# A convolution and state-space block: raw transposes for every pair, the residual on VectorE, and a new order of second pass, scan and out products

## What was changed

Pairs 1 to 7 now do what only pair 0 did: VectorE transposes the raw input ahead of the norm, and ScalarE's norm of `x_in` into `xn` is gone. The norm's scale and shift come in at the residual, which moves from GpSimd (an add) to VectorE (two operations, the second on one column); it stands between the products of units 2 and 4. On TensorE, `dct2` follows `state`, and `out_product` of the pair before follows the first two `diff`. On VectorE the state scan goes between the two halves of `y_norm`, and `dct_out` ahead of units 0 and 1. On ScalarE `out_sum` moves behind the exponentials of units 0 and 1. The wait of `state_y` for `out_sum` is split in halves.

```diff
 # GpSimd
-            def residual(m, p):
-                pool.wait_ge(dct_ready, m + 1)
-                x1_new = x1[m % 3]
-                nc.gpsimd.tensor_tensor(x1_new[:, :], x_in[p][:, :], x1_new[:, :], ALU.add).then_inc(x1_ready, 1)
...
-                residual(n + 1, 1 - p)
 # VectorE
+            def dct1(m, p, k):
+
+                dve.wait_ge(x_loaded[p], 16 * (k + 1))
+                dve.wait_ge(dct1_done, m)
                 nc.vector.transpose(wt[:, :].rearrange("p (v h) -> p v h", v=SIDE),
+                                    x_in[p][:, :].rearrange("p (h v) -> p v h", v=SIDE)).then_inc(wt_ready, 1)
+
+            def residual(m, p):
+
+                x1_new = x1[m % 3]
+                dve.wait_ge(dct_ready, m + 1)
+                dve.wait_ge(nb_ready, 2 * m + 1)
+                nc.vector.scalar_tensor_tensor(x1_new[:, :], x1_new[:, :], gs[0][:, 2:3], x_in[p][:, :],
                                                ALU.mult, ALU.add).then_inc(x1_scaled, 1)
+                dve.wait_ge(x1_scaled, m + 1)
+                nc.vector.scalar_tensor_tensor(x1_new[:, 0:1], gs[0][:, 3:4], float(SIDE), x1_new[:, 0:1],
                                                ALU.mult, ALU.add).then_inc(x1_ready, 1)
...
                 norm1_stats(m, mp, mk)
+                dct1(m, mp, mk)
                 norm_var(m, 0)
                 norm_shift(m, 0)
                 if later(n, 2):
                     out_gated(n - 2, p, k - 1)
-                dct1(m)
                 turn(n)
                 cb(n)
                 x_decayed(n)
                 dct2(m)
                 if later(n):
                     y_norm(n - 1, 0)
+                state(n)
+                if later(n):
                     y_norm(n - 1, 1)
-                state(n)
+                dct_out(m)
                 main(n, range(0, 2))
-                dct_out(m)
                 if later(n):
                     out_mean(n - 1)
                 state_y(n)
                 if later(n):
                     out_relu(n - 1)
-                main(n, range(2, 5))
+                main(n, range(2, 3))
+                residual(m, mp)
+                main(n, range(3, 5))
                 norm2_stats(m)
...
             y_norm(PAIRS - 2, 0)
+            state(PAIRS - 1)
             y_norm(PAIRS - 2, 1)
-            state(PAIRS - 1)
 # ScalarE
-            def norm1(m, p):
-                act.wait_ge(nb_ready, 2 * m + 1)
-                nc.scalar.activation(xn[:, :], x_in[p][:, :], ACT.Identity, scale=gs[0][:, 2:3], bias=gs[0][:, 3:4])\
-                    .then_inc(xn_ready, 1)
...
                 direct(n, 0)
-                norm1(m, mp)
                 xbc_silu(n, 1)
...
                 cb(n)
+                decay_exp(n, 0)
+                main(n, range(0, 2))
                 if later(n):
                     out_sum(n - 1)
-                decay_exp(n, 0)
-                main(n, range(0, 2))
                 decay_exp(n, 1)
 # TensorE
-                elif later(n):
-                    pe.wait_ge(o_ready, 2 * n)
-                for s in range(2):
+                for s in range(2):
+                    if later(n) and n < PAIRS - 1:
+                        pe.wait_ge(o_ready, 2 * n - 1 + s)
...
                 state(n)
-                if later(n):
-                    out_product(n - 1, 1 - p)
+                dct2(m)
                 decay_to(n, 0)
                 diff(n, 0)
                 diff(n, 1)
-                dct2(m)
+                if later(n):
+                    out_product(n - 1, 1 - p)
                 decay_to(n, 1)
                 state_y(n)
```

More of the change, by code:

```diff
@@ L114, in build @@
         x1 = [sb(f"x1_{i}", [P, LEN]) for i in range(3)]
-        xn = sb("xn", [P, LEN])
         wt = sb("wt", [P, LEN])
@@ L189, in build @@
             sem(n) for n in ("bn_part", "mv_ready", "gstat", "ve_done", "var_ready", "rstd_ready", "nb_ready"))
-        xn_ready, wt_ready, dct1_done, ht_ready, dct2_done, dct_ready, x1_ready = (
-            sem(n) for n in ("xn_ready", "wt_ready", "dct1_done", "ht_ready", "dct2_done", "dct_ready", "x1_ready"))
+        wt_ready, dct1_done, ht_ready, dct2_done, dct_ready, x1_ready = (
+            sem(n) for n in ("wt_ready", "dct1_done", "ht_ready", "dct2_done", "dct_ready", "x1_ready"))
         u_ready, uu_loaded = sem("u_ready"), sem("uu_loaded")
@@ L443, in norm1_stats @@
                 norm_stats(m, 0, x_in[p][:, :])
-            def dct1_raw():
-                dve.wait_ge(x_loaded[0], 16)
+            def dct1(m, p, k):
+                dve.wait_ge(x_loaded[p], 16 * (k + 1))
+                dve.wait_ge(dct1_done, m)
                 nc.vector.transpose(wt[:, :].rearrange("p (v h) -> p v h", v=SIDE),
[L449 to L455, removed]
+                                    x_in[p][:, :].rearrange("p (h v) -> p v h", v=SIDE)).then_inc(wt_ready, 1)
[4 more added lines that the diff above has]
+                nc.vector.scalar_tensor_tensor(x1_new[:, :], x1_new[:, :], gs[0][:, 2:3], x_in[p][:, :],
                                                ALU.mult, ALU.add).then_inc(x1_scaled, 1)
-                dve.wait_ge(x1_scaled, 1)
-                nc.vector.scalar_tensor_tensor(x1[0][:, 0:1], gs[0][:, 3:4], float(SIDE), x1[0][:, 0:1],
+                dve.wait_ge(x1_scaled, m + 1)
+                nc.vector.scalar_tensor_tensor(x1_new[:, 0:1], gs[0][:, 3:4], float(SIDE), x1_new[:, 0:1],
                                                ALU.mult, ALU.add).then_inc(x1_ready, 1)
[L461 to L465, removed]
             def dct2(m):
@@ L683, in step @@
                 parts(m)
-            dct1_raw()
+            dct1(0, 0, 0)
             norm1_stats(0, 0, 0)
@@ L691, in _ @@
             dct_out(0)
-            residual_raw()
+            residual(0, 0)
             norm2_stats(0)
```

## The program it belongs to

```python
x = x + _L0_conv_ref(_gn(x))          # group norm (pairs of channels), 2-D DCT of each 32x32 plane
x = x + _L1_conv_ref(_gn(x), ...)     # group norm, then a Mamba-2 block over the 1024 tokens
# _L0: y = einsum('bchw,vw->bchv', x, Wx); out = einsum('bchv,kh->bckv', y, Wy)
# _L1: zxbcdt = u @ in_proj_w.T -> z0, x0, z, xBC, dt
#      dt = softplus(dt + dt_bias); xBC = silu(causal 4-tap conv(xBC)); xs, B, C = split(xBC)
#      h = h * exp(dt * A) + dt * x_t * B_t; y_t = h . C_t      (4 heads of 16, state 32)
#      y = (y + D * xs) * silu(z); y = y * rsqrt(mean(y*y) + eps) * norm_w
#      out = concat(silu(z0) * x0, y) @ out_proj_w.T
#      out *= sigmoid(relu(mean(out) @ se_w1.T + se_b1) @ se_w2.T + se_b2)
# x: (16, 64, 32, 32) float32
```

## Baseline

| | |
|---|---|
| median of 3 runs | 392.23 us (389.66 to 393.92) |
| profiled execution | 392.18 us, span 390.3 us |
| TensorE busy, share of the span | 336.9 us, 86% |
| VectorE | 280.9 us, 72% |
| ScalarE | 238.1 us, 61% |
| GpSimd | 117.7 us, 30% |
| chain that ended last, by engine | PE 70%, DVE 16%, ACT 6%, issue 3%, POOL 2% |

### Its profile

One profiled execution on the slowest core, in us unless ns is written; L12 is line 12 of the kernel. 1 busy time (PEld: TensorE's weight loads), 2 busy tenths in 40 slices (PEclk: granted clock), 3 DMA queues, 4 the chain that ended last, 5 costly groups with the idle time before them and its releaser, 6 DMA issues.

```text
span 390.3 us, 7211 instructions
## 1 busy us (share of the span) xinstructions
PE 336.9 (86%) x2752; PEld 193.6 (50%) x2752; DVE 280.9 (72%) x547; ACT 238.1 (61%) x393; POOL 117.7 (30%) x124
## 2 busy tenths in 40 slices
PE   3459978999899989999899989999899989969751
PEld 1124754565555655465545654475446454556410
DVE  3645767858887877788786888787886788475552
ACT  1025566675865676675866676686767576665621
POOL 3400247012720346012810354022700263032400
PEclk9999999999999999999999999999999999997956
DMA  8963122312060224213061225113121304020211
GB/s 280 197 154 97 44 54 56 110 34 64 2 164 13 84 55 101 75 29 113 5 158 27 71 55 138 39 49 89 39 73 31 92 30 107 20 77 2 54 56 55
DMA packets 24946, 29.19 MB, mean 75 GB/s; under 512 B 19024, under 2 KB 19024, under 8 KB 24912
## 3 DMA queue, kind: packets, MB, share of 16 engines
q1 hardware_dynamic: 24912, 28.73, 28.5%
HBM read 8.67 MB, written 4.19 MB: 33 GB/s over the span
## 4 chain that ended last, share of the span: by engine, by line
PE 70%; DVE 16%; ACT 6%; issue 3%; POOL 2%; DMA 1%; DVEq 0%; POOLq 0%
PE fa L965 8%; PE bb L1001 7%; PE fa L966 7%; PE ba L1090 6%; DVE ystack L617 5%; PE fa L930 4%; PE fa L924 4%; DVE gmat L597 4%; PE ba L1028 4%; PE ba L1098 4%; PE fa L955 4%; PE bb L1064 3%; DVE stats L405 2%; PE fa L947 2%; PE bb L947 2%
## 5 line engine op out<-in xcount | busy, mean ns | idle before, releaser
L597 DVE TENSOR_TENSOR gmat<-bb,cbs 128x512 f32<-128x512 f32 x64 | 42.1, 681 | 23.1 <-ACT bb L804 23.1
L365 POOL TENSOR_TENSOR gmat<-gmat,cbs 128x512 f32<-128x512 f32 x32 | 40.8, 1274 | 27.2 <-ACT gmat L804 27.2
L1090 PE MATMUL ba<-gmat,xdt 128*32 128x128 f32 x1024 | 40.6, 282 | 8.0 <-POOL gmat L365 5.0
L325 POOL TENSOR_TENSOR gs<-gs,mhalf 128x1 f32<-128x1 f32 x16 | 8.8, 550 | 105.4 <-DVE gs L416 105.4
L804 ACT ACTIVATE bb<-bb 128x512 f32<-128x512 f32 x64 | 35.0, 575 | 6.3 <-PE bb L1064 6.2
L1090 PEld LDWEIGHTS ba<-gmat,xdt 128*32 128x32 f32 x1024 | 25.3, 110 | 25.0 <-issue 25.0
L965 PE MATMUL fa<-uu,conv_w 128*128 128x512 f32 x64 | 34.1, 614 | 0.0
L1001 PEld LDWEIGHTS bb<-ct,xbc 128*128 128x128 f32 x256 | 30.4, 192 | 6.9 <-issue 6.7
L1001 PE MATMUL bb<-ct,xbc 128*128 128x128 f32 x256 | 31.7, 277 | 1.4 <-ACT xbt L781 1.4
L966 PE MATMUL fa<-uu,conv_w 128*128 128x512 f32 x64 | 32.6, 590 | 0.0
L330 POOL TENSOR_TENSOR x<-x_in,x 128x1024 f32<-128x1024 f32 x7 | 16.6, 2370 | 47.2 <-DVE x L478 47.2
(11 more groups left out here) (141 smaller groups left out, 717.7 us busy)
## 6 DMA issues: line engine op xcount, KB each, us to landing
uu<-u SPq DMA_DIRECT2D x32, 256.0 KB, 4.5
x_in<-in_x SPq DMA_DIRECT2D x8, 512.0 KB, 5.6
ystack<-mlp SPq DMA_DIRECT2D x16, 256.0 KB, 3.7
out<-res SPq DMA_DIRECT2D x8, 512.0 KB, 2.7
rrow<-in_rrows SPq DMA_DIRECT2D x4, 512.0 KB, 8.5
ct<-xbc SPq DMA_DIRECT2D x16, 128.0 KB, 2.3
lrow<-in_lrows SPq DMA_DIRECT2D x2, 512.0 KB, 9.5
wgt<-in_weight SPq DMA_DIRECT2D x1, 803.5 KB, 6.1
```

The lines of the kernel that those rows point to most:

```text
L365: nc.gpsimd.tensor_tensor(gmat[v % GMATS][:, :, :], gmat[v % GMATS][:, :, :], cbs[:, b, i, :].unsqueeze(1).to_broadcast([P, HEADS, CHUNK]) ...
L597: nc.vector.tensor_tensor(gmat[v % GMATS][:, :, :], diff_banks[v % 4].rearrange("p (h i) -> p h i", h=HEADS), cbs[:, b, i, :].unsqueeze(1) ...
L1090: last = mm(ba[r:r + 2 * HDIM, s, j * CHUNK:(j + 1) * CHUNK], xdt[:, b, i, pair, odd * 2 * HDIM:(odd + 1) * 2 * HDIM], gmat[(2 * i + b) % ...
```

## A guess before measuring

TensorE, almost always busy, bounds the kernel by its waits for products of VectorE. From 392.2 us, six middle pairs add 4.8 and the last gives back 1: 396.0, taken as 395.5 us, range 387.5 to 400.

## On the chip

The kernel now needs 5.0% more time.

The changed kernel takes 410.84 us (median of 4 runs, 409.67 to 411.75) against 390.95 us for the kernel before on the same chip (4 runs): a ratio of 1.0496, with a 95% interval of 1.0422 to 1.0571. The direction was forecast, the size was not: the time lies above the range.

The account below looks back on a forecast made before the run.

Parts of the forecast that it names:

- its price of TensorE's wait: Middle pairs, unit 5: its product comes 0.8 us later and TensorE waits that longer, with nothing behind it making it up.
- The direction, the engine and the unit: Slower by over 1% (chance 0.42): VectorE's residual makes statistics and product of unit 5 0.8 us late for TensorE.
- the sum: Whole kernel: 392.2 + 4.8 for six middle pairs - 1 for the last = 396.0 us, taken as 395.5.
- The gain of the order: Up to the state product: 0.6 us less waiting, but ScalarE's exponential of unit 2 only some 0.3 us earlier.
- the net 0.8 us forecast per pair: Each of six middle pairs: residual 1.51 us, less 0.42 us of VectorE waiting and 0.3 us from earlier inputs.
- The first pair: The first pair, whose residual already had this form on VectorE: comes out even.
- the last: The last pair, with only the scan earlier: gives back about 1 us.
- What was called worth nothing: Raw transpose in idle time of VectorE, and ScalarE's norm 1 beside the path: nothing gained from either.
- The way to the other side: Residual fits into VectorE's waits; 0.6 us kept, GpSimd's unit 3 adds 0.3: 386 us; faster by over 1%: 0.20.

## Looking back

### Why the prediction was wrong: right about the place, but without the clash and the clock

The main cause of the measured 411 us is the place of VectorE's residual. Put between the products of units 2 and 4, it and GpSimd's product of unit 3 shut each other out, TensorE waits 3.02 us for the two engines in each pair instead of 1.19, and its clock then falls to half. With the residual moved ahead of the state product, and all else as changed, the kernel took 384.29 us instead of 410.84. The clash is not all of it: with the residual ahead and two statistics in its old place, beside which GpSimd's product kept its 1.27 us, the kernel took 399.43 us. So VectorE work of like length that does not clash costs 15.1 us in this place, most of it in pairs where the clock fell, and the residual costs 26.6 us. The step of the prediction that failed is its price of TensorE's wait: it took the wait for unit 5 to cost its own length, 0.8 us more per pair, and had no term for the clock behind it and none for the clash ahead of it. A middle pair lost 2.92 us (46.05 - 43.13). The middle pairs add up, all at the same mark, the first DCT pass:

| step | period | part |
|---|---|---|
| kernel before | 43.13 us | |
| new order alone (383.16 us in all) | 42.35 us | -0.78 |
| with the residual's 1.28 us, without its one-column part, pairs at the full clock | 43.04 us | +0.69 |
| with the one-column part, TensorE kept busy by matmuls whose results are not used (398.03 us) | 44.18 us | +1.14 |
| the change as it is | 46.05 us | +1.87 |

- **The direction, the engine and the unit were right.** The forecast was that the residual on VectorE would make the product of unit 5 late and that TensorE would wait for it. It waits 1.55 us there, and waited 0.60 us before. With only the raw transpose and the residual taken over, on the old order, the kernel took 420.4 us, 28.2 us more than the kernel before; with only the order taken over it took 383.16 us. So the residual costs the 28 us, and the order gains. TensorE's wait for GpSimd's product of unit 3 was not in the sum: it rose from 0.59 to 1.47 us.
- **The residual was priced from a place where nothing stood beside it.** The sum had 1.51 us, from pair 0, where GpSimd has no product to make. In pairs 1 to 7 the one-column operation took 1.10 us instead of 0.16, so that the residual held VectorE 2.41 us (195.04 to 197.45). The rows show what it stands behind: it ends with GpSimd's product (197.45 and 197.44), and that product, of 1.27 us in the kernel before, takes 2.34 us beside the first part of the residual and ends 1.12 us behind it. With the residual where GpSimd was idle, the operation took 0.16 us and the product 1.27 us. Both parts read two tensors from SBUF, and so does GpSimd's product. VectorE's products, which read one of their operands from PSUM, and its statistics, with one operand, ran beside GpSimd at their usual length. The Trainium skill has this as a rule, in "SBUF — State Buffer", "Who interferes with whom": a VectorE instruction with two SBUF inputs and a GpSimd instruction that reads SBUF contend, as the two engines share a pair of SBUF ports that acts as an exclusive lock. By that rule the clash could have been read from the change; the rows here agree with it.
- **The gain of the order was put too low.** The prediction let the exponential of unit 2 come 0.3 us earlier. Counted from the same mark it came 0.78 us earlier: at 11.40 us behind the first DCT pass (193.82 - 182.42) instead of 12.18 (142.20 - 130.02). With the order alone it came at the same 11.40 us (139.71 - 128.31), and the two waits behind it summed to 1.20 us as before (1.19), so that this is the whole 0.78 us of the period. This error and the one above had opposite signs. By luck, then, the net 0.8 us forecast per pair is near the 1.05 measured at the full clock (44.18 - 43.13), and the kernel whose clock was kept up, 398.03 us, would have been in the range.
- **The clock was missing from the sum, and was its largest term.** "TensorE waits that longer, with nothing behind it that makes it up" took a wait to cost its own length. In the changed kernel, in a middle pair from 182.42 to 228.23, the two waits are followed by some 6.8 us at a granted clock of 0.50, from about 198.8 to 205.6, in which 16 matmuls of 0.64 us take 1.08. This is worth 1.87 us per middle pair. With matmuls whose results are not used put into the two waits the clock stayed at 1.00 and the kernel took 12.8 us less, though it had 192 more TensorE instructions to do (2944 against 2752).
- **The first pair was no exception, and the last gave back more than forecast.** The first was to come out even. It took 45.38 us against 41.69 (86.89 - 45.20), 3.7 us more, and 42.50 with the unused matmuls in the two waits, so that 2.9 us of it are the clock. The last was to give back about 1 us. From the first product for that pair's z gate on, the rest of the kernel took 57.77 us against 60.31, 2.5 us less. With five middle pairs at 2.92 us, 3.3 us in the sixth and a start that is 0.4 us shorter, these make the 18.6 us by which the span grew.
- **What was called worth nothing was worth nothing.** With the residual ahead of the state product, the raw transpose and the missing ScalarE norm give the same 42.35 us period as the new order with the old norm and GpSimd's residual, and the whole kernel 384.29 us against 383.16.
- **The way to the other side did exist, but in another place.** "If the residual fits into waits of VectorE" was priced at 386 us. Moved ahead of the state product, it does fit, at 384.29 us. That the figure is so near is partly chance: it was made from 0.9 us per pair, and a middle pair gave 0.78 (43.13 - 42.35).

What stays open is which pairs fall to the low clock when the wait is of middling size. With two statistics in the residual's place (waits of 0.39 and 1.59 us), and likewise with the residual but without its one-column part (1.47 and 0.41 us), the clock fell in three of five middle pairs with the same instructions in each.

### What to carry to other kernels

Before an operation is moved to VectorE, look at what GpSimd does in the new place: where both read their tensors from SBUF, the later one here was done only after the earlier, and even an operation on one column then cost nearly the length of GpSimd's (1.10 and 1.27 us). Price it from a row that has the same neighbours, not from one where the other engine is idle. And where TensorE is nearly always busy, a forecast of a longer wait needs a second term for the low clock that may follow: here 1.87 us per pair behind 1.83 us of added waits.

### What the runs showed of the hardware

- A 128x1 operation of VectorE took 1.10 us beside a GpSimd product and 0.16 us without one; the product of 1.27 us had up to 2.34 us in the records.
- Useless matmuls made the kernel 12.8 us faster: TensorE's busy time rose to 354.3 us while the mean granted clock rose from 0.914 to 0.962.
- The clock can fall in one pair and stay in the next with the same instructions (45.39 and 43.13 us per pair with two statistics in the place between the products of units 2 and 4).
